# Convolution taps of one half block moved from TensorE to VectorE, the normed tiles from VectorE to GpSimd, and two gate blocks moved ahead of the products of B and C

### Which function is being tuned?

```python
def _L0_attn_ref(x, ...):            # x: 16 images x 36 tokens x 192, layer-normed
    res = x + _mamba2(_rmsnorm(x, norm1_w), ...)
    h = _rmsnorm(res, norm2_w)
    return jax.nn.gelu(h @ mlp_W1, approximate=False) @ mlp_W2

def _mamba2(u, in_proj_W, conv_w, conv_b, dt_bias, A_log, D, ssm_norm_w, out_proj_W):
    zxbcdt = u @ in_proj_W
    z = zxbcdt[..., :D_INNER]                                  # the gate, 384 channels
    xBC = zxbcdt[..., D_INNER:D_INNER + CONV_DIM]              # x 384, B 128, C 128 channels
    dt = jax.nn.softplus(zxbcdt[..., -NHEADS:] + dt_bias)
    xBC = jax.nn.silu(_causal_dwconv(xBC, conv_w, conv_b))     # 4 taps along the 36 tokens
    ...
    y = _ssd_scan(xh, dt, A, Bm, Cm) + xh * D[None, None, :, None]
    y = _rmsnorm(y.reshape(...) * jax.nn.silu(z), ssm_norm_w)
    return y @ out_proj_W

h = _L0_tok_ref(x, ...)                                        # patch embedding
h = h + _L0_attn_ref(_layernorm(h), ...)
h = h + _L0_ffn_ref(_layernorm(h), ...)                        # 8 experts, top 2
```

### What was edited?

`DIAGONAL_ITEM` is item 3 alone, the first stretch of the middle x block. Item 9, its second stretch, is now evacuated by ScalarE with the last tap's weight and the bias, and VectorE adds its three other taps from PSUM, alternating with those of item 7. The silu of this block is one instruction over both stretches. GpSimd computes the five tiles of `xln` between its two sets of taps; VectorE no longer does. TensorE makes four gate blocks, not two, ahead of the products of B and C, and the last two stand behind the transposes of groups 1 and 3.

```diff
--- before.py
+++ after.py
@@ -77,7 +77,7 @@
 
 
 DIAGONAL = 3
-DIAGONAL_ITEMS = [3, 9]
+DIAGONAL_ITEM = 3
 POOLED_ITEMS = [4, 8]
 
 IN_COLUMNS = [(0, 2 * P), (2 * P, PROJ_X)]
@@ -493,6 +493,12 @@
                 g.tensor_tensor(in_l[:, j, PROJ_X:PROJ], w_in[:, j, PROJ_X:PROJ],
                                 in_h[:, j, PROJ_X:PROJ].bitcast(F32), ALU.subtract).then_inc(in_z_lo, 1)
             pool_taps(POOLED_ITEMS[0])
+            pool.wait_ge(power_done, POW_X + 1)
+            pool.wait_ge(h0_done, NT)
+            for k in range(NT):
+                m = TILES[k][1]
+                g.tensor_scalar(xln[0:m, k, :], h0[0:m, k, :], mv[0:m, k, 0:1], rstd[0:m, k:k + 1],
+                                ALU.subtract, ALU.mult).then_inc(xln_done, 1)
             pool.wait_ge(da_ready, 1)
             pool_taps(POOLED_ITEMS[1])
             for n, (t0, m) in enumerate(GROUPS):
@@ -599,7 +605,7 @@
                 w = V_CONVW + CONV_SRC[q] * TAPS + TAPS - 1
                 b = V_CONVB + CONV_SRC[q]
                 act.wait_ge(proj_done, n + 1)
-                if q == DIAGONAL:
+                if n == DIAGONAL_ITEM:
                     a.copy(xraw[:, 0, t0:t0 + m], src).then_inc(based, 1)
                     return
                 if q == POOLED:
@@ -617,22 +623,12 @@
 
             def take_diagonal():
 
-                q, h = CONV_ITEMS[DIAGONAL_ITEMS[0]]
+                q, h = CONV_ITEMS[DIAGONAL_ITEM]
                 t0, m = PARTS[h]
                 b = V_CONVB + CONV_SRC[q]
                 act.wait_ge(diag_done, 1)
-                a.activation(conv[:, q, t0:t0 + m], bank[CONV_BANK[DIAGONAL_ITEMS[0]]][:, 0:m], ACT.Identity,
+                a.activation(conv[:, q, t0:t0 + m], bank[CONV_BANK[DIAGONAL_ITEM]][:, 0:m], ACT.Identity,
                              bias=vec[:, b:b + 1]).then_inc(diag_used, 1)
-
-            def silu_diagonal():
-                q, h = CONV_ITEMS[DIAGONAL_ITEMS[1]]
-                t0, m = PARTS[h]
-                b = V_CONVB + CONV_SRC[q]
-                act.wait_ge(diag_used, 1)
-                a.activation(conv[:, q, 0:t0], conv[:, q, 0:t0], ACT.Silu).then_inc(silu_done, 1)
-                act.wait_ge(diag_done, 2)
-                a.activation(conv[:, q, t0:t0 + m], bank[CONV_BANK[DIAGONAL_ITEMS[1]]][:, 0:m], ACT.Silu,
-                             bias=vec[:, b:b + 1]).then_inc(silu_done, 1)
 
             def silu(q, done, count):
                 act.wait_ge(done, count)
@@ -676,7 +672,8 @@
             silu(B_, proj_used, 4)
             silu(C_, proj_used, 5)
             silu(X0, proj_used, 6)
-            silu_diagonal()
+            act.wait_ge(diag_used, 1)
+            silu(DIAGONAL, proj_used, 7)
             silu(X0 + 2, pool_conv, 2)
             take_gate(0)
             take_gate(1)
@@ -986,13 +983,7 @@
                             ALU.mult).then_inc(da_ready, 1)
             tap(6, 1)
             tap_pair((5, 6), (2, 3))
-            tap_pair((7,), range(1, TAPS))
-
-            dve.wait_ge(power_done, POW_X + 1)
-            for k in range(NT):
-                m = TILES[k][1]
-                v.tensor_scalar(xln[0:m, k, :], h0[0:m, k, :], mv[0:m, k, 0:1], rstd[0:m, k:k + 1],
-                                ALU.subtract, ALU.mult).then_inc(xln_done, 1)
+            tap_pair((7, 9), range(1, TAPS))
 
             for n, (t0, m) in enumerate(GROUPS):
                 dve.wait_ge(g_done, 1 if n < 4 else 2)
@@ -1368,9 +1359,8 @@
                 mm(dst, in_h[:, 1, c0:c0 + P], xc[:, t0:t0 + m], start=False, stop=False)
                 mm(dst, in_l[:, 1, c0:c0 + P], xc[:, t0:t0 + m], start=False, stop=True).then_inc(proj_done, 1)
 
-            def diagonal(n):
-
-                item = DIAGONAL_ITEMS[n]
+            def diagonal(item):
+
                 t0, m = PARTS[CONV_ITEMS[item][1]]
                 pe.wait_ge(diag_ready, TAPS)
                 pe.wait_ge(based, item + 1)
@@ -1387,7 +1377,7 @@
                 t0, m = PARTS[h]
                 if n in (6, 7):
                     pe.wait_ge(proj_used, n - 5)
-                if n == DIAGONAL_ITEMS[1]:
+                if n == 9:
                     pe.wait_ge(proj_used, 3)
                 product192(bank[CONV_BANK[n]][:, 0:m], in_h, in_l, P * q, P, t0, m).then_inc(proj_done, 1)
 
@@ -1438,7 +1428,7 @@
             dt_column(0)
             dt_column(1)
             turn(1)
-            diagonal(0)
+            diagonal(DIAGONAL_ITEM)
             first_item(5)
             for n in range(2, NG):
                 ins = dt_column(n)
@@ -1462,10 +1452,9 @@
                 if n in (3, FULL - 1):
                     ins.then_inc(seg_done, 1)
 
-            diagonal(1)
             pe.wait_ge(in_z_lo, 2)
-            gate_item(0)
-            gate_item(1)
+            for n in range(4):
+                gate_item(n)
             pe.wait_ge(based, len(CONV_ITEMS))
             pe.wait_ge(silu_done, 2)
             for n, (t0, m) in enumerate(GROUPS):
@@ -1473,9 +1462,8 @@
                          start=True, stop=True)
                 if n in (3, NG - 1):
                     ins.then_inc(g_done, 1)
-            gate_item(2)
-
-            pe.wait_ge(silu_done, NQ + 1)
+
+            pe.wait_ge(silu_done, NQ)
             for n, (t0, m) in enumerate(GROUPS):
 
                 if n in (1, 2):
@@ -1485,8 +1473,8 @@
                 for c in range(IC):
                     ins = turn_to(XT[n % 4][0:m, c * P:(c + 1) * P], conv[:, X0 + c, t0:t0 + m], ident[:, :])
                 ins.then_inc(xt_done, 1)
-                if n in (1, 3, 5):
-                    gate_item(3 + n // 2)
+                if n in (1, 3):
+                    gate_item(4 + n // 2)
 
 
             def mixed(n):
```

### What does the profiler show before the change?

One profiled execution on the slowest core, in us unless ns is written; L12 is line 12 of the kernel. 1 busy time (PEld: TensorE's weight loads), 2 busy tenths in 40 slices (PEclk: granted clock), 3 DMA queues, 4 the chain that ended last, 5 costly groups with the idle time before them and its releaser, 6 DMA issues.

```text
span 146.7 us, 2878 instructions
## 1 busy us (share of the span) xinstructions
PE 136.6 (93%) x949; PEld 125.7 (86%) x949; DVE 111.1 (76%) x313; ACT 96.7 (66%) x232; POOL 38.0 (26%) x74
## 2 busy tenths in 40 slices
PE   7999999999969879999979998989999999999990
PEld 2779889889968769997957897979999999999990
DVE  0047997979795379498947789999797878798773
ACT  3026898998776968294248949746969495959400
POOL 6551496236986628020020030000000000000000
PEclk9999999999999999999999999999999999999999
DMA  4999950000000000000000318396150604100012
GB/s 124 394 404 402 399 216 0 2 4 4 0 0 0 0 4 0 0 0 0 0 7 0 108 44 292 87 263 195 69 169 26 172 16 138 50 0 0 0 58 67
DMA packets 6029, 13.63 MB, mean 93 GB/s; under 512 B 672, under 2 KB 1784, under 8 KB 6016
## 3 DMA queue, kind: packets, MB, share of 16 engines
q1 hardware_dynamic: 6016, 13.47, 27.4%
HBM read 13.00 MB, written 0.46 MB: 92 GB/s over the span
## 4 chain that ended last, share of the span: by engine, by line
PE 61%; DVE 17%; ACT 9%; DMA 4%; issue 3%; POOL 2%; SPq 2%; DVEq 0%; ACTq 0%
PE bank L1559 11%; PE bank L1349 6%; PE bank L1561 5%; PE bank L1353 5%; PE bank L1351 5%; PE bank L1352 5%; PE bank L1350 5%; PE bank L1309 4%; DMA pt<-in_patches_b 4%; PE bank L1380 3%; ACT hid L743 3%; DVE hid L1171 2%; ACT hid_parts L754 2%; PE bank L1549 2%; PE bank L1503 2%
## 5 line engine op out<-in xcount | busy, mean ns | idle before, releaser
L743 ACT ACTIVATE hid<-bank,w_e 128x256 f32<-128x256 f32 (+1 forms) x48 | 23.3, 501 | 10.1 <-PE bank L1353 8.9
L1559 PE MATMUL bank<-e,hid_parts 128*128 128x384 f32 (+1 forms) x99 | 29.2, 361 | 0.0
L1561 PE MATMUL bank<-e,hid_parts 128*128 128x192 f32 (+1 forms) x99 | 24.8, 251 | 0.0
L781 ACT CAST hid_parts<-hid 128x256 fp32r<-128x256 f32 (+1 forms) x48 | 19.6, 431 | 7.0 <-DVE hid L1171 7.0
L1171 DVE TENSOR_TENSOR hid<-hid,pt 128x256 f32<-128x256 f32 (+1 forms) x36 | 15.9, 453 | 6.0 <-ACT hid L743 5.9
L1180 DVE TENSOR_TENSOR hid_parts<-hid,hid_parts 128x256 fp32r<-128x256 f32 x48 | 19.5, 416 | 0.8 <-ACT hid_parts L781 0.7
L1559 PEld LDWEIGHTS bank<-e,hid_parts 128*128 128x128 f32 (+1 forms) x99 | 18.4, 186 | 0.7 <-DVE hid_parts L1180 0.2
L1561 PEld LDWEIGHTS bank<-e,hid_parts 128*128 128x128 f32 (+1 forms) x99 | 18.7, 189 | 0.0
L1349 PE MATMUL bank<-xa_h,e_h 128*128 128x256 f32 (+1 forms) x48 | 14.8, 308 | 0.9 <-DVE e_l L1082 0.5
L1351 PE MATMUL bank<-xa_h,e_l 128*128 128x256 f32 (+1 forms) x48 | 14.2, 295 | 0.0
L1353 PE MATMUL bank<-xc,e_l 128*128 128x256 f32 (+1 forms) x48 | 14.1, 295 | 0.0
(11 more groups left out here) (240 smaller groups left out, 357.9 us busy)
## 6 DMA issues: line engine op xcount, KB each, us to landing
w_e<-in_first SPq DMA_DIRECT2D x8, 385.5 KB, 4.0
w_e<-in_second SPq DMA_DIRECT2D x8, 288.0 KB, 2.9
pt<-gate_rows SPq DMA_DIRECT2D x6, 288.0 KB, 4.8
pt<-in_patches_a SPq DMA_DIRECT2D x3, 448.0 KB, 4.3
pt<-in_patches_b SPq DMA_DIRECT2D x2, 480.0 KB, 5.8
w_m<-in_mlp SPq DMA_DIRECT2D x1, 768.0 KB, 10.0
w_in<-in_in_x SPq DMA_DIRECT2D x1, 642.0 KB, 7.4
w_m<-in_mlp SPq DMA_DIRECT2D x1, 576.0 KB, 8.6
```

Source lines behind the costliest of these rows:

```text
L743: a.activation(hid[:, chunk, t0:t0 + m], bk[:, 0:m], ACT.Gelu, bias=bias)\
L781: a.copy(hid_h[:, s * HC + c, t0:t0 + m], hid[:, s * HC + c, t0:t0 + m]).then_inc(hid_hi, 1)
L1559: mm(both, hid_h[:, chunk0 + c, t0:t0 + m], pair, start=start and c == 0, stop=False)
L1561: ins = mm(high, low, w[:, c, 0, :], start=False, stop=stop and c == chunks - 1)
```

### How fast was the old version?

| what | value |
|---|---|
| median of 3 runs | 151.26 us (151.26, 151.67, 148.63) |
| profiled execution: its own time, its span | 148.41 us, 146.7 us |
| TensorE matmul busy | 136.6 us (93%) |
| VectorE busy | 111.1 us (76%) |
| ScalarE busy | 96.7 us (66%) |
| GpSimd busy | 38.0 us (26%) |
| granted TensorE clock | 9 tenths or more in all 40 slices |
| chain of waits, by engine | PE 61%, DVE 17%, ACT 9%, DMA 4%, issue 3%, POOL 2% |

### What did the forecast say?

From 28 to 41 us TensorE's order of work looked like the bound, with ScalarE's silu also awaited. Mixing products 1.0 us earlier, less some 0.4 given back, made about 0.6 us less: 150.5 us, range 147.5 to 151.7.

### What happened to the run time?

New time over old: 1.027, so slower.

The changed kernel took 152.56 us (median of 4 executions, 152.53 to 154.02) against 149.94 us of the kernel before (median of 4, 148.29 to 151.67): 1.7% more. It is slower; whether by more than 2% stays open, as the ratio of 1.027 has a 95% interval of 1.017 to 1.037. The profiled execution took 152.53 us with a span of 150.8 us, 4.1 us longer than the span of before.

A forecast was written before the change was run, and what follows sets the result against it.

The forecast's parts named there:

- TensorE's second diagonal block: Matmuls of 2.33 us at 28.58 us on TensorE, claimed to leave the chain of waits, with gates moving up in their place.
- ScalarE's silus: Ahead of the transposes: 0.61 us each, starting about 0.2 us later, claimed to decide how much of the 2.33 us stays.
- GpSimd's normed tiles: Ahead of GpSimd's second taps: five tiles at about 0.60 us, 3.0 us in all, claimed to fit into 3.84 us idle.
- 0.4 given back behind: Behind the mixing products: VectorE's copies and ScalarE's and GpSimd's order give back some 0.4 of the 1.0 us gained.
- Its sum: Mixing products start 1.0 us earlier, some 0.4 us is given back behind them: about 0.6 us less in all.
- the strongest way to slower: GpSimd's normed tiles cost 1.5 us each or more; fifth silu and all transposes slip by 1.5 us; about 151.8 us.
- the spread of the kernel before: Runs of the kernel before lie 3 us apart, more than the sum; the range has to hold both ends.

### Why was the prediction wrong?

The main cause is TensorE's clock. The change takes 2.33 us of matmuls from TensorE; TensorE then waits 1.96 us instead of 1.12 ahead of the first output product, from 40 us on, and its granted clock falls from 1.00 to 0.50 at 43.3 us and comes back at 56.9. The first product of the MLP moves from 52.10 to 56.19 us: 4.09 us, the whole difference of the two spans (150.8 and 146.7 us). With that gap filled by seven matmuls whose result is not used, the changed kernel took 149.44 us (the kernel before beside it 149.33), with nothing started earlier.

The prediction was 150.5 us, 147.5 to 151.7, from a gain of about 0.6 us. Its steps, one by one:

- It said that TensorE's second diagonal block leaves the chain of waits, and that ScalarE's silus then decide. This was borne out: the products of B and C were forecast near 31.9 us and started at 31.83, the transposes near 33.7 and at 33.46, the mixing products near 37.2 and at 37.30 instead of 38.20.
- It put GpSimd's normed tiles at 0.60 us each, taken from an addition of as many columns, so that they fit into 3.84 us of idle time. They were mis-sized: 1.10 us each (5.49 us for five), so GpSimd's second taps began at 29.79 us and not 28.26. That this cost nothing was luck, by about 0.5 us: the taps ended at 32.26, ahead of the fifth silu. With the tiles back on VectorE the median was no better (153.41 us).
- Of 1.0 us gained, it had 0.4 given back behind, a figure with no row behind it. That was too little: all but 0.06 us was. The first output product needs two subtractions on VectorE, for the low parts of the scan's output. They began 0.83 us earlier and ended at 41.77 us, against 41.84 before, because GpSimd's subtraction for the first MLP weight ran beside them to 40.80 (40.84 before). With that cut to 16 columns, the two took 1.05 us instead of 2.56, and the first output product started at 40.85 instead of 41.92 us. The Trainium skill, GPSIMD Engine Reference, section Specifications, lists GpSimd's SBUF interfaces as shared with VectorE, with contention for VectorE instructions that read two SBUF inputs; these subtractions do, and the 1.05 against 2.56 us agree.
- Its sum took TensorE's idle time as free and the durations of its matmuls as fixed: it had no term for them. This is the step that failed, and it turned the sign: the gain became idle time, and the idle time a lower clock. Output matmuls followed one another every 0.11 us at 42.5 us and every 0.21 us at 45.5. The Trainium skill, TensorE: Matmul & The Clock Gate, section What's actually happening, says that a block sets the clock "based on how busy the PE has been recently"; the busy 2.04 us of four from 38 to 42 us, against 2.88 before, agree.
- It saw the strongest way to slower in GpSimd's tiles at 1.5 us or more. They were slow, at 1.10 us, and harmless. No rival named the clock, though the page of the profile before shows it slice by slice.
- It took the spread of the kernel before, 148.3 to 151.7 us, as something to allow for. Most likely that was the same effect: in 20 later executions of the kernel before, on one chip, the time went with the granted clock, 148.2 to 148.4 us at 1.00 and 151.2 to 151.5 at 0.964 to 0.966. So the kernel before loses clock too, but less often and less far: of 27 executions beside the later runs, 3 were at 0.955 or below, and of the changed kernel all four.

That idle time in this place is enough was shown on the kernel before, without the change: with its first output product made to wait longer (2.71 us idle) it took 154.68 us at clocks of 0.940 to 0.953; with that gap filled by ten matmuls, 149.47 us, all ten executions at 0.988 or more. Without the longer wait and the fill, 12 of 20 executions on that chip were at 0.977 or below. The changed kernel itself was never seen at full clock. Its nearest kin at full clock gained nothing: 148.73 us with the tiles back on VectorE, 148.59 and 148.67 with the gates in their old order and 148.52 with the gap filled, against 148.17 to 148.56 us of the kernel before at clocks of 0.995 or more.

Open: what decides in a given execution whether the clock falls. With the old order of gates it fell at 32 us in one profile, behind 1.37 us of idle time, and over eleven executions the clock ranged from 0.941 to 1.00. The changed kernel as such has four executions only, none of them beside the runs that vary it, so how often it keeps its clock elsewhere isn't known.

### What carries over to other kernels?

Where TensorE is busy nearly all the time, taking work from it pays only if what follows can start earlier; otherwise the place of the work becomes idle time, and idle time can cost more than the work did (here 4.1 us for 0.84 us more of it). Read the granted clock of every execution before believing a spread, and compare executions at the same clock. Before moving work off TensorE, find which other engine's wait ends last behind it; a few matmuls without use in the gap tell whether a loss is the clock.

### What was not expected of the hardware?

- The clock fell after an idle stretch of 1.96 us with matmuls on both sides, and stayed at 0.50 for 13.6 us although TensorE was then busy 11.94 of 12 us, by the modelled busy time.
- Five tiles of 128 x 192 with two per-partition scalars took GpSimd 1.10 us each, against 0.41 us on VectorE (2.03 us for five in the trace of before).
- Two subtractions of 128 x 324 on VectorE took 1.05, 1.80 or 2.56 us, by how long GpSimd's subtraction ran beside them: not at all, 0.80 us or 1.59 us. The first of the two ended 0.35 us after GpSimd's instruction both when it had begun at 39.21 us and when it had begun at 40.04.
